# Half of each edge batch's multiplication on ScalarE, and another order for the work behind the edges, in a graph layer with attention and experts

**Trace summary.** The page is one execution under the profiler, slowest core; times in us unless marked ns, Lnnn a source line. Parts: engine busy times, 40 slices in busy tenths (PEclk is TensorE's granted clock), DMA queues, the critical chain, the costliest instruction groups (busy, mean ns, idle before and its releaser), DMA issues.

```text
span 1486.0 us, 24323 instructions
## 1 busy us (share of the span) xinstructions
PE 1219.2 (82%) x7992; PEld 872.4 (59%) x7993; DVE 903.5 (61%) x1752; ACT 392.8 (26%) x1067; POOL 760.8 (51%) x630
## 2 busy tenths in 40 slices
PE   3789946757778876699999998354899999999995
PEld 2645523435445544445555555244899999999994
DVE  8589879789989987566656555686322333333321
ACT  1300011421111110144343341132233333333331
POOL 1070000888888887777777777550133333333331
PEclk9889967878889888999999999655899999999998
DMA  5535374322222223343333333674022222222223
GB/s 176 203 122 188 140 291 141 118 82 72 68 75 76 71 70 90 103 118 99 114 111 110 112 100 113 273 261 152 22 36 36 36 35 35 35 35 35 38 38 102
DMA packets 67562, 153.61 MB, mean 103 GB/s; under 512 B 12961, under 2 KB 41558, under 8 KB 66262
## 3 DMA queue, kind: packets, MB, share of 16 engines
q0 software_dynamic: 32640, 75.27, 20.6%
q1 hardware_dynamic: 33478, 74.93, 14.3%
q10 hardware_dynamic: 1360, 2.33, 0.4%
HBM read 131.76 MB, written 23.92 MB: 105 GB/s over the span
## 4 chain that ended last, share of the span: by engine, by line
PE 56%; DVE 21%; POOL 10%; issue 6%; DMA 5%; DVEq 1%; ACT 1%; SPq 0%; POOLq 0%; ACTq 0%
PE ps L1531 13%; PE ps L1541 12%; PE ps L1239 11%; POOL arena L845 9%; DVE arena L1797 6%; PE ps L1180 4%; PE ps L1435 2%; PE ps L1447 2%; PE ps L1189 2%; PE ps L1268 1%; DMA arena<-h_d,tables 1%; PE ps L1147 1%; DMA h_d<-arena 1%; DMA acc<-xn_d,tables 1%; PE ps L1393 1%
## 5 line engine op out<-in xcount | busy, mean ns | idle before, releaser
L845 POOL DMA_INDIRECT arena<-h_d,tables x440 | 536.5, 1219 | 134.0 <-issue 128.9
L1239 PE MATMUL ps<-arena 128*128 128x264 f32 x880 | 255.2, 446 | 93.0 <-DVE acc L1806 77.2
L1239 PEld LDWEIGHTS ps<-arena 128*128 128x128 f32 x880 | 186.8, 221 | 154.1 <-issue 88.1
L887 POOL DMA_INDIRECT sum_d<-acc,tables x56 | 89.9, 1605 | 253.6 <-DVE acc L2171 246.0
L1531 PE MATMUL ps<-acc 128*128 128x128 f32 x1792 | 211.4, 277 | 0.0
L1531 PEld LDWEIGHTS ps<-acc 128*128 128x128 f32 x1792 | 206.5, 193 | 0.3
L1541 PE MATMUL ps<-arena,acc 128*128 x896 | 202.5, 379 | 0.0
L1541 PEld LDWEIGHTS ps<-arena,acc 128*128 128x128 f32 x896 | 166.1, 190 | 20.3
L1821 DVE TENSOR_TENSOR arena<-arena 128x1024 f32<-128x1024 f32 x110 | 134.3, 1221 | 67.8 <-DMA arena<-h_d,tables 67.3
L1109 ACT ACTIVATE acc<-ps,b_s 128x128 f32<-128x128 f32 x448 | 127.7, 368 | 120.5 <-PE ps L1531 120.5
L1055 ACT ACTIVATE arena<-ps 128x1024 f32<-128x1024 f32 (+1 forms) x112 | 98.3, 929 | 218.9 <-PE ps L1435 218.9
(11 more groups left out here) (363 smaller groups left out, 1426.4 us busy)
## 6 DMA issues: line engine op xcount, KB each, us to landing
arena<-dl_d SPq DMA_DIRECT2D x22, 640.0 KB, 6.6
arena<-lo_d SPq DMA_DIRECT2D x16, 784.0 KB, 4.5
arena<-h_d,tables POOLq DMA_INDIRECT x440
arena<-in_w SPq DMA_DIRECT2D x4, 1664.0 KB, 12.2
arena<-in_w SPq DMA_DIRECT2D x4, 1632.0 KB, 24.4
arena<-hi_d SPq DMA_DIRECT2D x16, 343.0 KB, 5.1
h_d<-arena SPq DMA_DIRECT2D x25, 128.0 KB, 2.5
sum_d<-res SPq DMA_DIRECT2D x5, 640.0 KB, 6.3
```

The costliest lines, as they stand in the source:

```text
L845: pool.indirect_dma_start(gb[u][:, k, 0:D], None, h_d, bass.IndirectOffsetOnAxis(tsrc[:, j:j + 1], 0)).then_inc(s_gg[u], 16)
L887: pool.indirect_dma_start(sum_d, bass.IndirectOffsetOnAxis(pidx[:, j:j + 1], 0), ys[j % 2], None, compute_op=ALU.add).then_inc(s_fy, 16)
L1239: last = MM(ps[:, 6 + s, 0:ACOL], oh[b % OB][:, m, :], gb[u][:, m, :], start=(k == 0), stop=(k == TE - 1))
```

**Old kernel.**

| | us |
|---|---|
| median of three runs | 1489.79 (1482.92 to 1490.13) |
| profiled execution, its own time | 1487.99 |
| span of its instructions | 1486.0 |
| edges, first gather to last accumulate | 266.9 to 946.6 |
| tail of the edges | 946.7 to 1058 |
| experts | 1058 to 1486 |

**Task.**

```python
edge_index = jnp.stack([src, dst])
xn = _layernorm(x, axis=-1)
x = x + _L0_gnn_ref(xn, edge_index, ...) + _L0_mix_ref(xn[None], ...)[0]
x = x + _L0_ffn_ref(_layernorm(x, axis=-1)[None], ...)[0]
```

```python
e = jnp.exp(e - m[dst])
msg = alpha[:, :, None] * h[src]
out = jax.ops.segment_sum(msg, dst, num_segments=N)
```

**Change tried.** Of the four chunks of a batch DVE multiplies the first two (`KA = 2`); ACT multiplies the other two with eight activations of 128x64, one for each chunk and head, whose scale is the edge weight. For this ACT now waits for the gather of the batch (`s_gg`), and it does so at the place of the batch's own step, where before it copied the weight columns two batches ahead. In the first stretch that place moves ahead of `squares` and `q_out` of the step.

In the tail: the last batch is aggregated and accumulated ahead of the last output tile of the mix; DVE, not GpSimd, computes the own rows of the first chunk and adds `res` itself; DVE takes reciprocal and shift of chunk c-1 right after the multiplication of chunk c, not at the end of its turn; ACT alternates normalizing a tile and copying the transpose of the tile before it, and takes a chunk's square root after the copies of the chunk before; the slot one-hots are built in three parts of 9, 8 and 8 tiles for each k, and PE starts on each part.

```diff
             def scaled_messages(b):
+                u = b % NBUF
+                m = b * SB * TE
+                act.wait_ge(s_gg[u], 16 * SB * TE * (b // NBUF + 1))
+                for k in range(KA, SB * TE):
+                    for h in range(GH):
+                        v = gb[u][:, k, h * GD:(h + 1) * GD]
+                        ins = A_.activation(v, v, ACT.Copy, scale=wm[:, m + k, h:h + 1])
+                ins.then_inc(s_wc, 1)
             def edge_columns(step):
                 for b in edges(step):
-                    if b + 2 < NBT:
-                        weight_columns(b + 2)
+                    weight_columns(b)
+                    scaled_messages(b)
...
                     norms(t - 1)
+                if step > S_BULK:
+                    edge_columns(step)
                 if t < NT:
                     squares(t)
...
-                    weight_columns(0)
-                    weight_columns(1)
-                edge_columns(step)
...
-                    v = gb[u][:, :, 0:D].rearrange("p k (h c) -> p k h c", c=GD)
-                    V.tensor_tensor(v, v, over(wm[:, m:m + SB * TE, 0:GH], GD), ALU.mult).then_inc(s_msg, 1)
+                    v = gb[u][:, 0:KA, 0:D].rearrange("p k (h c) -> p k h c", c=GD)
+                    V.tensor_tensor(v, v, over(wm[:, m:m + KA, 0:GH], GD), ALU.mult).then_inc(s_msg, 1)
...
+            aggregate(NBT - 1)
             for m in range(mixed(RQ, 0), NT):
                 pe.wait_ge(s_mor, m)
                 pe.wait_ge(s_rbc, RQ)
                 mix_out(m)
-            aggregate(NBT - 1)
...
             for k in range(TOPK):
-                pe.wait_ge(s_slots, k + 1)
                 for t in range(NT):
+                    if t in SLOT_AT:
+                        pe.wait_ge(s_slots, len(SLOT_AT) * k + SLOT_AT.index(t) + 1)
```

More of the change, by code:

```diff
@@ L47 @@
 NBUF, OB = 8, 3
+KA = 2
 EN, ED = 17, 16
@@ L859, in _ @@
             pool.wait_ge(s_hl, 16 * KD * NBK)
-            for c in range(LC):
+            for c in range(1, LC):
                 for g in range(KD):
@@ L1078, in tokens_T @@
                 A_.copy(g2T[u], ps[:, 5 + u, 0:D].rearrange("p (k n) -> p k n", k=KD)).then_inc(s_gtc, 1)
[L1079 to L1085 removed]
+            for c in range(LC):
+                act.wait_ge(s_var2, c + 1)
+                A_.activation(wait_s[:, c * LW:(c + 1) * LW], wait_w[:, c * LW:(c + 1) * LW], ACT.Sqrt).then_inc(s_sd2, 1)
+                act.wait_ge(s_shf, c + 1)
+                for t in range(c * LW, (c + 1) * LW + 1):
+                    if t < (c + 1) * LW:
                         A_.activation(xn2[:, t, :], res[:, t, :], ACT.Identity, bias=shift2[:, t:t + 1],
                                       scale=wait_w[:, t:t + 1]).then_inc(s_xn2, 1)
[L1088 to L1089 removed]
+                    if t > c * LW:
+                        tokens_T(t - 1, (t - 1) % 2, (t - 1) // 2)
             act.wait_ge(s_sel, 1)
@@ L2014, in _ @@
                     add_mixed(mixed(r, c - 2))
+            for s in range(SB):
+                accumulate(NBT - 2, s)
+            for s in range(SB):
+                accumulate(NBT - 1, s)
             for m in range(mixed(RQ, 0), NT):
                 add_mixed(m)
-            for b in (NBT - 2, NBT - 1):
-                for s in range(SB):
-                    accumulate(b, s)
             dve.wait_ge(s_accd, NS)
@@ L2061, in best, with scales @@
                 st(ins)
+            def scales(c):
+                q = slice(c * LW, (c + 1) * LW)
+                dve.wait_ge(s_sd2, c + 1)
+                st(V.reciprocal(wait_w[:, q], wait_s[:, q]))
+                V.scalar_tensor_tensor(shift2[:, q], mv2[:, q, 0], -1.0, wait_w[:, q], ALU.mult, ALU.mult).then_inc(s_shf, 1)
+            dve.wait_ge(s_hl, 16 * KD * NBK)
             for c in range(LC + 1):
@@ L2066, in _ @@
                     v = accv[:, q, 0:D].rearrange("p t (h c) -> p t h c", h=GH)
+                    if c == 0:
+                        for g in range(KD):
+                            w = own_rows(c, g).rearrange("p t (h c) -> p t h c", c=GD)
+                            V.tensor_tensor(w, w, over(f2[:, q, 2 * g:2 * g + 2], GD), ALU.mult)
                     st(V.tensor_tensor(v, v, over(f1[:, q, :], GD), ALU.mult))
-                    dve.wait_ge(s_own, c + 1)
+                    if c == 0:
+                        st(V.tensor_tensor(accv[:, q, 0:D], accv[:, q, 0:D], res[:, q, :], ALU.add))
+                    else:
+                        scales(c - 1)
+                        dve.wait_ge(s_own, c)
                     for g in range(KD):
```

33 lines of the change are left out of this document (12 added, 21 removed).

**After the run.** Faster: a run takes 2.4% less time than it did.

The changed kernel takes **1452.95 us** (median of 4 executions, 1449.06 to 1454.93), the kernel before beside it 1488.58 (4 executions): a ratio of 0.976, 95% interval 0.9733 to 0.9786. The prediction was 1448 us in a range of 1432 to 1474. The profiled execution took 1454.93 us, its span is 1452.8, 33.2 us shorter than the 1486.0 of before. One disturbed execution of a kernel further down (4257 us, `warm3`) is left out of its numbers.

The account below looks back on a forecast made before the run. The gather stream, a ring of DVE and PE from 310 to 570 us, and PE from 660 to 894 us were taken as bounds. Edge 31, tail 8 and slots 1.7 gave 40.7 us off 1487.99; forecast 1448, range 1432 to 1474.

Parts of the forecast that it names:

- The edge part: Start to the last accumulate: its end comes at 915.5 us in place of 946.6, 31 us gained.
- The stream's gain: Gather stream: gathers lose 26 us less to the shorter DVE multiplication, bounds 0 and 38; last gather at 910 us.
- L x L / 2.5: Gather stream: average delay by a blocking DVE instruction of length L met at random, 0.59 us for 1.22, 0.19 for 0.68.
- the first rival: Gather stream: the shorter instruction may meet the same gathers, so their loss stays; 20 us gained in all, 1468 us; 12 in 100.
- From the last gather's start to the last accumulate: End of the edge part: 3.65 us to landing, 2.2 on ACT, about 2.5 for PE and accumulate, less ACT and DVE's overlap.
- Where it comes out: Edge part: of the 26 us, some 14 by the first pair sums, 3 from 617 to 894 us, the rest at the end.
- cost 0: ACT's new work in the n phases: 4.6 of PE's 5.85 us a step, fitting the gaps ahead of the squares, costs nothing.
- a sign of being wrong: Signs named: the mean gather stays, PE waits for ACT's squares, or the stretch from 660 to 894 us grows.
- Gain 0 in the ring: 310 to 570 us: 1.1 us less DVE work a step gains 0, bounds 0 and 22 us, since PE is later.
- ScalarE's time for one activation: ACT's multiplication: 0.25 us for each 64-column activation, bounds 0.17 and 0.51, so 2.2 us a batch with the column copy.
- The third rival: n phases: ACT becomes the bound at 0.51 us an activation, a step takes 6.8 us; 1531 us; 6 in 100.
- The tail: After the edge part: 8 us up to the gates, bounds 3 and 11, plus 1.7 from slot one-hots, bounds 0 and 2.4.

Follow-up runs that it names:

- warm3: The changed kernel with three unread 128x512 products on TensorE ahead of each first-stretch step's edge sums: 1441.4, 1442.2 and 1460.8 us; run again, median 1442.77 us.
- extra_onehot2: The changed kernel with every edge batch's one-hot written twice on VectorE, with a wait ahead of the second (110 instructions of 0.68 us more): 1473.63 us.
- no_act: The changed kernel without ScalarE's multiplication, two of four chunks of each batch left unweighted, ScalarE copying only the weight columns: 1448.02 us.
- ka1: The changed kernel with VectorE multiplying one chunk of each batch and ScalarE three: 1450.26 us.
- pool_first: The changed kernel with the own rows of the tail's first chunk back on GpSimd: 1455.95 us.
- edges_only: The kernel before with the multiplication shared between DVE and ACT and nothing of the tail's changes: 1464.95 us.

**Why the prediction was right, and where its terms were off.**

**The edge part, 31 us predicted, 21.5 measured.** The mechanism is the predicted one: gathers are shorter (1173 ns; 1160 predicted), the ring keeps its 13.4 us, and the series over one to four chunks shows that less VectorE work under the gathers does it. Three sizes were off.

- *The stream's gain, 26 us predicted, 20.2 measured* (last gather from 936.19 to 916.02 us). The step that failed is L x L / 2.5. It predicted a loss of 12 us to the shorter instruction, from 38; by the traces it fell from 39.9 to 17.9. The series gives 42.8, 27.9, 17.9 and 4.3 us for 1.22, 0.95, 0.69 and 0.42 us, where the square from the first would give 26, 14 and 5 for the other three. The formula takes the starts as random, and `extra_onehot2` shows that they are not: the same 0.69 us cost 0.9 us there and 17.9 here. That is the reason which the first rival had given, at a quarter of its price. `pairs` and the one-hots took 1.8 us more than before.
- *From the last gather's start to the last accumulate, 5.5 us predicted, 9.14 measured.* The parts stood in the prediction (3.65, 2.2, 2.5) and came out at 3.73, 2.12 and 3.29. What failed is "less what ACT and DVE overlap": VectorE's half does run beside ScalarE's, but shortens nothing, since PE waits for the last of eight activations.
- *Where it comes out.* 12.4 us at the first pair sums (604.9; near 603 predicted) agree with 14. In the n phases "cost 0" for ScalarE was an average over steps. Three steps take two batches, 4.4 us of ScalarE ahead of the squares, and PE waits 1.2 us for it in each. The prediction had named this wait as a sign of being wrong; it came, but small. The gaps of the earlier trace rows were those of steps with one batch. `no_act` prices all of ScalarE's part at 3 to 5 us.

**Gain 0 in the ring** was right, and the reason given, that PE is the later one, is borne out by `pairs`' longer wait (35.4 us for 22.3). What the prediction did not ask is why PE is late: 1.6 us of each step are its clock behind an idle gap, and the kernel before has the same gap. The windows of the earlier trace rows hold a granted clock for the ring, and it was not used.

**ScalarE's time for one activation**, 0.25 us from rows, is 0.240 us from start to start in the trace, and eight take 2.02. The page named in the prediction, "ScalarE: Activation LUTs" of the Trainium skill, gave an estimate of 0.24; the trace agrees. The third rival, ScalarE as the bound of every step, did not come: even twelve activations a batch (`ka1`) leave the single steps at their 22.6 us for four.

**The tail, 8 + 1.7 us predicted, 9.4 measured** (8.9 + 2.0 - 1.5). That the sum agrees is in part luck, since its parts were off both ways. The first chunk took 12.9 us from the factors to the statistics where it took 10.6:

```profile
931.55 3.47 DVE L2091 TENSOR_TENSOR arena<-arena 128x640 f32<-128x640 f32 x2
934.42 4.73 POOL L869 TENSOR_TENSOR arena<-arena,res 128x640 f32<-128x640 f32 x2
934.94 2.81 DVE L2092 TENSOR_TENSOR acc<-acc,arena 128x1280 f32<-128x1280 f32 x1
937.79 2.70 DVE L2094 TENSOR_TENSOR acc<-acc,res 128x1280 f32<-128x1280 f32 x1
939.11 4.31 POOL L865 TENSOR_TENSOR arena<-arena 128x640 f32<-128x640 f32 x2
940.53 3.57 DVE L2099 TENSOR_TENSOR res<-acc,arena 128x640 f32<-128x640 f32 x2
```

These lines of the changed kernel show both engines slowed. VectorE's pairs of 128x640 take 3.5 us where 1.55 is the undisturbed pair, and GpSimd's two additions 4.7, where they took 3.0 beside an idle VectorE in `pool_first`. The loss is 2.3 us; 0.7 was taken. It is what the prediction's sentence on the Trainium skill, "SBUF — State Buffer", section "SBUF: two separate sides", had worked out from one instruction at a time on the shared ports, and `pool_first` shows the other side of it. So ScalarE's first tile came 18.4 us behind the factors, in place of 22.7 before and 16.8 forecast. From it to the last chunk's scores it was 38.8 us where 41.4 were forecast, at a spacing of 7.8 us a chunk (7.7), which made the loss good. The slots gained 2.0 us (1.7 predicted). The 1.5 us lost ahead of the factors (the mix's addition, L2014 above) were not foreseen.

**2.2 us in the experts**, which are not touched, were not in the sum. They lie within the 425.6 to 428.1 us which that part takes in the traces of all kernels here: luck of the profiled execution.

So 31 was 21.5, 9.7 was 9.4, and 2.2 came by itself: 33.1 in place of 40.7, and 1453 in place of 1448.

**What to carry to other kernels.**

- When work moves to an idle engine, read its time in the fullest step, not in the average one. Eight activations a batch fitted in every n step but the three with two batches, where PE waited 1.2 us each, and had nothing to hide them at the last batch.
- Work on VectorE with both inputs in SBUF is also paid by the gathers that GpSimd starts under it. Shorter instructions cost them less, but so does the same instruction at another place (17.9 and 0.9 us): look at which gathers start under it, not at a mean. Moving a large two-input operation from VectorE to GpSimd in the tail gained nothing here; moving work to ScalarE did.
- In a ring of engines, look at the granted clock of the engine that is late. An idle gap also slows the products behind it: three useless products in the gap gave back 7 to 10 us here, where moving two chunks to ScalarE gave 21 (1474.0 to 1453.0).

**What the runs showed of the hardware.**

- Sixteen aggregate products took 5.48 us at a granted clock of 0.69 behind an idle gap of 2.71 us, and 3.90 us at 1.00 when PE was kept busy.
- On VectorE the accumulate, which begins with a register load, came 0.84 us behind the instruction ahead of it when a wait for that instruction's end stood between, and 0.13 us behind when the wait stood one instruction earlier; such a wait without a register load took 0.04 us. 110 of the first, with 110 reductions, were 58 us.
- A reduction with one input (128x512) held none of the 61 gathers that started under it; a one-hot of the same size and length, with two inputs, held 46 of 52, for 10.2 us. The accumulate, with one input in SBUF and one in PSUM, held none of 32.
- A small 128x5 operation on VectorE took 1.15 us while GpSimd worked, and 0.17 us without.
- The same ring (`edges_only`, `pool_first` and the changed kernel) had three steps of 11.8 us in two executions and one in the third, the others at 13.4: single steps vary without any edit.
